# Graph attention with pairs of attends and a PSUM rotation of four banks

## The chip, the cores and the metric

The kernel runs on one core of one Trainium2 chip. Its metric is the device time of one execution, in microseconds (us). "Time" below is the median of several executions; the profile is one more execution, taken by the hardware profiler, and its span runs from the first to the last instruction of the core.

## The reference

x is 32 batches of 128 rows by 512 features, with one condition vector of 512 per batch. All in fp32:

```python
vcq = concat([v, q_exp], -1)                 # q_exp: the condition, or 0 where a row of v sums to 0
self_feat = vcq @ W_self.T + b_self
output = self_feat
for d in range(2):                           # the adjacency and its transpose
    A = (adj_f if d == 0 else swapaxes(adj_f, 1, 2))[:, :, :20, :]
    cond = A.sum(-1); vb = A @ w_bias + b_bias
    kv = self_feat[:, :20]
    qh = self_feat @ Wq[d].T + bq[d]; kh = kv @ Wk[d].T + bk[d]        # 16 heads of 32
    aff = where(cond > 0, qh . kh / sqrt(32), NEG) + vb
    w = softmax(aff, -1)                     # over the first 20 rows only
    output += (w @ kv) @ Wout[d] per head + bout[d]
return v + relu(output)
```

## The kernel before

The 32 batches are worked on in G = 8 groups of GB = 4. A prelude (the first 121 us) splits all weights into a high and a low part, so that each large product is three matmuls per slice of 128 features (`three_pass`, L428 to L435: high by high L432, high by low L433, low by high L434), and computes keys (`kT`) and projected values (`v_dram`) of all first 20 rows at once. Then a loop over g = 0 to 6 does, on all engines at once, the self features and queries of group n = g + 1 and the softmax attention of group g. Each engine has its own order of work, written out by hand; semaphores couple them.

**TensorE (PE)**, L629 to L666, in one turn of the loop: `self_features(n, 0)` (13 matmuls of 432 columns), `scores(g, 0)` for batches 0 and 1 (64 calls on tiles of 32 rows, 128 records in the trace), self features 1 to 3, `scores(g, 2)`, queries 0 and 1 (12 matmuls of 512 columns each), `attend(g, 0)`, queries 2 and 3, `attend(g, 1)`, queries 4 to 6, `attend(g, 2)`, query 7, `attend(g, 3)`. An attend (L566 to L583) multiplies the weights of a batch (`wT`) with its values (`v_bd`): 16 calls on tiles of 64 by 32, 32 records. It waits for `wt_done`, the turned weights of its batch, and for `sf_added`, since half of its output always goes to bank 7 (`out_ps`).

**PSUM banks.** Banks 0 to 3 are for the scores. The units of the list `MAIN` (sums, self features, queries, one bank per attend) rotate over the three banks of `RING`; `fresh(u)` (L504) makes a unit wait until the unit three before it in the list was read out (`main_freed`, L186). Bank 7 is outside the rotation.

**VectorE (DVE)**, L1086 to L1126: `turn_scores` (L965) brings scores from PSUM to `s`; `top` (L971) the maxima; `total` (L976) and `invert` (L981) the sums and reciprocals; `turn_weights` (L990) turns `w` to `wT` (two buffers, so it waits for the attend two batches before); `add_heads` (L998, L1000) adds an attend's output to `sf`, which is batch b's row of two alternating buffers; `self_low` (L954) makes the low part of the self features, which query 0 waits for; `mark` (L943) makes the one-hot rows that a group's self features need; `edge_count`, `edge_weight` (L911) and `edge_bias` make the mask and bias of a coming group.

**ScalarE (ACT)**, L815 to L847: `round_self` (L731) and `keep_self` (L738) read the self features, `fill_kv` (L725, L726) fills the first 20 rows of `sf` and `sf_hi` and waits until the results of the group before last have left that `sf` buffer; `exponent` (L768); `query_out` (L758); `clamp` (L751), which waits for `add_heads`; `round_x` (L708) and `sum_rows` (L714).

**GpSimd (POOL)**, L1303 to L1327: `add_comb` (L1225), `shift` (L1233) and `normalise` (L1242) of each batch's softmax, `result` (L1204) adding x, `x_low` (L1181) making the low part of the next group's x, which its first self features wait for, and `kv_low` (L1209).

**SyncE (SP)** issues every DMA, L384 to L424, in a queue of its own. `load_res` loads a batch's x for `result`; `x_res` has two slots, so it waits for the store of two batches before.

The chain of one batch's softmax is then: scores, turn_scores, add_comb, top, shift, exponent, total, invert, normalise, turn_weights, attend, add_heads, clamp, result, store. The last group is done in finer parts (L649 to L666, L1127 to L1174).

Of the kernel before, what the change touches and what calls it, by code (L numbers as in the profile page):

```python
# [17 lines left out]
def cond_gat_kernel(nc, xkT, xrT, xT, condT, member, adj, WvO, WqqT, b_self, w_bias, b_bias, WqT, bq, WkT, bk,  # L18
# [15 lines left out]
    with ExitStack() as ctx:  # L34
# [53 lines left out]
        x_tok = sb("x_tok", [P, GB, F])  # L88

# [3 lines left out]
        out_ps = bank[7]  # L93
# [8 lines left out]
        xres_full = [sem(f"xres_full{k}") for k in range(2)]  # L102
        stored = [sem(f"stored{k}") for k in range(2)]
# [50 lines left out]
        RING = (6, 4, 5)  # L154
        MAIN = [("sum", 0, 0)] + [("self", 0, o) for o in range(FC)] + [("sum", 1, 0)] + [("query", 0, o) for o in range(HP)]
        for g in range(G - 2):
            n = g + 1
            MAIN += [("self", n, o) for o in range(FC)] + [("query", n, 0), ("query", n, 1), ("heads", g, 0), ("query", n, 2),
                                                           ("query", n, 3), ("heads", g, 1), ("query", n, 4), ("query", n, 5),
                                                           ("query", n, 6), ("heads", g, 2), ("query", n, 7), ("heads", g, 3)]  # L160
        MAIN += [("self", G - 1, o) for o in range(FC)] + [("query", G - 1, 0), ("query", G - 1, 1), ("heads", G - 2, 0)]
        MAIN += [("query", G - 1, o) for o in range(2, 4)]
        MAIN += [("heads", G - 2, 1)] + [("query", G - 1, o) for o in range(4, 10)] + [("heads", G - 2, 2)]
        MAIN += [("query", G - 1, o) for o in range(10, 12)] + [("heads", G - 2, 3)]
        MAIN += [("query", G - 1, o) for o in range(12, 16)] + [("heads", G - 1, 0), ("heads", G - 1, 1)]
# [17 lines left out]
        def main_bank(u):  # L183
            return bank[RING[MAIN.index(u) % 3]]

        def main_freed(u):  # L186
            kind, g, o = u
            if kind == "sum":
                return onehot_done, g + 1
            if kind == "heads":  # L190
                return sf_added, g * GB + o + 1
# [30 lines left out]
        def _(sp):  # L222
# [84 lines left out]
            def load_res(g, b):  # L307
                i = g * GB + b
                if i >= 2:
                    sp.wait_ge(stored[b % 2], i // 2 * 16)  # L310
                sp.dma_start(x_res[:, b % 2], xT[i]).then_inc(xres_full[b % 2], 16)

            def store(g, b):
                i = g * GB + b
                sp.wait_ge(result_done, i + 1)
                sp.dma_start(out[i], x_res[:, b % 2]).then_inc(stored[b % 2], 16)

            def store_part(k):
# [3 lines left out]
                             ).then_inc(stored[b % 2], 16)  # L322
# [61 lines left out]
            for g in range(G):  # L384
                n = g + 1
                if g > 0:
                    store(g - 1, 3)
                    load_res(g, 0)
                    load_res(g, 1)
                    if n < G:  # L390
                        load_values(n)
                if g + 3 < G:
                    load_tokens(g + 3)
# [5 lines left out]
                if n < G:  # L399
                    load_res(g, 2)  # L400
                if n + 2 < G:
                    load_raw(n + 2, 0)
                    load_raw(n + 2, 1)
# [5 lines left out]
                if n < G:  # L409
                    load_res(g, 3)  # L410
# [12 lines left out]
            for k in range(2):  # L423
                sp.wait_ge(stored[k], 16 * (G * GB // 2 + 1))  # L424

        @block.tensor
        def _(pe):
# [76 lines left out]
            def fresh(u):  # L504
                i = MAIN.index(u)
                if i >= 3:
                    old = MAIN[i - 3]
                    pe.wait_ge(*main_freed(old))
                    if old[0] == "self":
                        pe.wait_ge(sf_kept, old[1] * FC + old[2] + 1)  # L510
                else:
# [54 lines left out]
            def attend(g, b):  # L566
                i = g * GB + b
                own = fresh(("heads", g, b))
                pe.wait_ge(wt_done, i + 1)
# [4 lines left out]
                if i > 0:  # L574
                    pe.wait_ge(sf_added, i)
                for hp in range(HP):
                    f = hp // 2 % 2
                    for e in range(2):
                        rows, to = slice((e ^ f) * 2 * MP, ((e ^ f) + 1) * 2 * MP), (hp % 2 * 2 + e) * DH
                        mm = nc.tensor.matmul((out_ps if f else own)[to:to + DH, hp // 4 * N:(hp // 4 + 1) * N],  # L580
                                              v_bd[g % 2][rows, b, hp, :], wT[i % 2][rows, head_slot(hp), :],
                                              start=True, stop=True)
                mm.then_inc(pv_done, 1)  # L583
# [45 lines left out]
            for g in range(G - 1):  # L629
# [18 lines left out]
                attend(g, 3)  # L648
            g, n = G - 2, G - 1  # L649
            for o in range(4, HP + 1):  # L650
# [3 lines left out]
            attend(g, 2)  # L654
            queries(n, HP + 2)
            queries(n, HP + 3)
            attend(g, 3)
# [4 lines left out]
            attend(n, 0)  # L662
            scores_part(1)
            attend(n, 1)
# [4 lines left out]
        def _(act):  # L669
# [145 lines left out]
            for g in range(G - 1):  # L815
                n = g + 1
                if g > 0:
                    clamp(g - 1, 3)
# [4 lines left out]
                self_out(n, 2)  # L823
                exponent(g, 0)
                self_out(n, 3)
# [6 lines left out]
                clamp(g, 0)  # L832
                exponent(g, 2)
                query_out(n, 2)
# [595 lines left out]
```

## Time and profile before

| | |
|---|---|
| time, median of 3 executions | 418.98 us (418.35 to 419.1) |
| the profiled execution, its own time | 421.31 us |
| its span | 418.8 us, so 2.5 us lie around it |
| granted TensorE clock, mean | 0.986 |
| DMA | 55.00 MB in 38704 packets, 131 GB/s |

In a timeline row the columns are the start from the beginning of the span, the duration (both us), engine, line, operation, output and input, shapes, count, and in brackets how long the engine had been idle before it and what ended that. PEld is TensorE's weight loading, which runs beside its matmuls. "issue" is idle time in which nothing that the profile shows was waited for. Ends of matmuls are modelled, so starts are used. A row with a count merges several instructions: its duration runs from the first start to the last end.

### The profile page before, as it was taken

The numbers are of one execution on the slowest core, as the hardware profiler recorded it, in microseconds if no ns is written. First come the engines' busy times: TensorE is split into PE (matmuls) and PEld (weight loads), VectorE is DVE, ScalarE is ACT, GpSimd is POOL, SyncE is SP. The second block draws the span as 40 slices with busy tenths as digits, with TensorE's granted clock in tenths as the row PEclk, the third lists the DMA queues.
The fourth block names the chain that finished last, engine by engine and source line by source line (L and its number), as shares of the span: only waits on it lengthen the run. The fifth ranks groups of instructions, "written<-read, shape, count | busy, mean of one in ns | idle before, by whom it ended". The sixth has DMA issues, their size and how long they took to land.

```text
span 418.8 us, 11263 instructions
## 1 busy us (share of the span) xinstructions
PE 403.0 (96%) x4808; PEld 338.0 (81%) x4808; DVE 285.0 (68%) x402; ACT 203.3 (49%) x352; POOL 241.3 (58%) x191
## 2 busy tenths in 40 slices
PE   6999999999999999999999999999999999989973
PEld 5889998897888778877877797778778877879862
DVE  2467427316307886889688968886886889687687
ACT  5238375352455544645454555545544633444241
POOL 5343009420306972796379467927882796478695
PEclk9899999999999999999999999999999999999996
DMA  7870096643164045434463446355444601321125
GB/s 228 277 265 15 6 307 192 190 147 113 42 177 109 7 136 144 156 123 133 150 193 115 120 117 195 100 150 147 143 139 132 170 32 56 101 69 52 55 77 175
DMA packets 38704, 55.00 MB, mean 131 GB/s; under 512 B 9712, under 2 KB 23280, under 8 KB 38008
## 3 DMA queue, kind: packets, MB, share of 16 engines
q1 hardware_dynamic: 38656, 54.31, 43.0%
q8 instruction: 37, 0.61, 0.6%
q14 instruction: 11, 0.09, 0.1%
HBM read 41.96 MB, written 11.02 MB: 127 GB/s over the span
## 4 chain that ended last, share of the span: by engine, by line
PE 72%; POOL 11%; DVE 7%; issue 4%; DMA 3%; ACT 2%; SPq 1%; POOLq 0%; DVEq 0%
PE psum L432 22%; PE psum L434 20%; PE psum L433 20%; PE psum L561 4%; POOL s L1225 4%; PE psum L580 3%; POOL x_res L1204 2%; POOL s L1233 1%; DMA stage<-in_WvO_dram 1%; POOL w L1242 1%; POOL kv_lo L1216 1%; PE psum L530 1%; DMA out_dram<-x_res 1%; DVE adj_b L911 1%; DVE wT L990 1%
## 5 line engine op out<-in xcount | busy, mean ns | idle before, releaser
L432 PE MATMUL psum<-sf_hi,wq_hi 128*128 128x512 f32 (+1 forms) x288 | 109.0, 378 | 1.2 <-DVE sf_lo L954 1.1
L433 PE MATMUL psum<-sf_lo,wq_hi 128*128 128x512 f32 (+1 forms) x288 | 105.5, 366 | 0.0
L434 PE MATMUL psum<-sf_hi,wq_lo 128*128 128x512 f32 (+1 forms) x288 | 105.2, 365 | 0.0
L758 ACT ACTIVATE qT<-psum,bq_c 128x512 f32<-128x512 f32 (+1 forms) x72 | 45.8, 638 | 71.2 <-PE psum L434 71.2
L432 PEld LDWEIGHTS psum<-sf_hi,wq_hi 128*128 128x128 f32 x288 | 54.2, 188 | 16.5 <-issue 5.2
L1181 POOL TENSOR_TENSOR x_lo<-x_raw,x_hi 128x864 fp32r<-128x864 f32 x16 | 39.0, 2435 | 45.8 <-ACT x_hi L708 45.8
L434 PEld LDWEIGHTS psum<-sf_hi,wq_lo 128*128 128x128 f32 x288 | 54.3, 189 | 9.0
L433 PEld LDWEIGHTS psum<-sf_lo,wq_hi 128*128 128x128 f32 x288 | 54.3, 189 | 7.9
L1204 POOL TENSOR_TENSOR x_res<-sf,x_res 128x512 f32<-128x512 f32 x30 | 38.6, 1287 | 37.8 <-ACT sf L751 24.3
L1242 POOL TENSOR_TENSOR w<-s,t_red 128x640 f32<-128x640 f32 x30 | 38.3, 1277 | 32.1 <-DVE t_red L981 32.1
L965 DVE STREAM_TRANSPOSE s<-psum 128x1024 f32<-128x1024 f32 x30 | 36.7, 1227 | 28.6 <-PE psum L561 28.6
L1225 POOL TENSOR_TENSOR s<-s,comb 128x640 f32<-128x640 f32 x30 | 46.7, 1558 | 5.2 <-DVE s L965 4.9
L432 PE MATMUL psum<-x_hi,wv_hi 128*128 128x432 f32 x128 | 47.3, 369 | 0.0
L434 PE MATMUL psum<-x_hi,wv_lo 128*128 128x432 f32 x128 | 45.9, 359 | 0.0
L433 PE MATMUL psum<-x_lo,wv_hi 128*128 128x432 f32 x128 | 45.8, 358 | 0.0
L954 DVE SCALAR_TENSOR_TENSOR sf_lo<-psum,bself_c,sf_hi 128x432 fp32r<-128x432 f32 x32 | 21.2, 662 | 28.4 <-ACT sf_hi L731 20.6
L1233 POOL TENSOR_TENSOR s<-s,t_red 128x640 f32<-128x640 f32 x30 | 38.0, 1278 | 0.4 <-DVE t_red L971 0.4
L751 ACT ACTIVATE sf<-sf 128x512 f32<-128x512 f32 x30 | 18.9, 631 | 37.7 <-DVE sf L1000 37.7
L990 DVE STREAM_TRANSPOSE wT<-w 128x1024 f32<-128x1024 f32 x30 | 36.6, 1222 | 0.8 <-POOL w L1242 0.8
L971 DVE TENSOR_REDUCE t_red<-s 128x32 f32<-128x640 f32 x30 | 24.5, 818 | 11.7 <-POOL s L1225 11.2
L738 ACT ACTIVATE sf<-psum,bself_c 128x432 f32<-128x432 f32 x32 | 19.7, 620 | 23.7 <-PE psum L530 17.4
L768 ACT ACTIVATE s<-s 128x640 f32<-128x640 f32 x30 | 22.1, 736 | 18.5 <-POOL s L1233 18.4
(115 smaller groups left out, 763.6 us busy)
## 6 DMA issues: line engine op xcount, KB each, us to landing
x_res<-in_xT_dram SPq DMA_DIRECT2D x30, 256.0 KB, 2.9
out_dram<-x_res SPq DMA_DIRECT2D x30, 256.0 KB, 3.4
x_raw<-in_xrT_dram SPq DMA_DIRECT2D x16, 432.0 KB, 4.0
x_tok<-in_xrow_dram SPq DMA_DIRECT2D x6, 864.0 KB
adj_a<-in_adj_dram SPq DMA_DIRECT2D x8, 440.0 KB, 4.0
adj_b<-in_adj_dram SPq DMA_DIRECT2D x8, 440.0 KB, 4.6
v_dram<-v_out SPq DMA_DIRECT2D x20, 128.0 KB, 2.5
v_bd<-v_dram SPq DMA_DIRECT2D x32, 80.0 KB
```

What stands on the lines that cost most here:

```text
L432: nc.tensor.matmul(ps, a_hi(c), b_hi(c), start=(c == 0), stop=False)
L433: nc.tensor.matmul(ps, a_hi(c), b_lo(c), start=False, stop=False)
L434: mm = nc.tensor.matmul(ps, a_lo(c), b_hi(c), start=False, stop=(close and c == FC - 1))
L758: nc.scalar.activation(qT[:, hp, toks], main_bank(("query", g, o))[:, 0:toks.stop - toks.start], ACT.Identity, bias=bq_c[:, hp:hp + 1]).th ...
L965: nc.vector.transpose(s[i % 3][:].rearrange("p a m -> p (a m)"), aff[b % 2].rearrange("p a n -> p (a n)")).then_inc(s_done, 1)
L971: nc.vector.tensor_reduce(t_red[i % 3][:], s[i % 3][:, :, 0:M], AX_X, ALU.max).then_inc(s_maxed, 1)
L990: nc.vector.transpose(wT[i % 2][:].rearrange("p h n -> p (h n)"), w[i % 2][:].rearrange("p a m -> p (a m)")).then_inc(wt_done, 1)
L1181: nc.gpsimd.tensor_tensor(x_lo[:, :, cols], x_raw[:, h], x_hi[:, :, cols].bitcast(F32), ALU.subtract).then_inc(x_split, 1)
L1204: nc.gpsimd.tensor_tensor(slot, sf[g % 2][:, :, b, :].rearrange("p (c q) n -> p q c n", q=2), slot, ALU.add).then_inc(result_done, 1)
L1225: nc.gpsimd.tensor_tensor(view, view, comb[g % 2][:, b, :].rearrange("p (q m) -> p q m", q=NB).unsqueeze(1).broadcast_to([P, HP, NB, M]), ...
L1233: nc.gpsimd.tensor_tensor(s[i % 3][:, :, 0:M], s[i % 3][:, :, 0:M], t_red[i % 3][:].unsqueeze(2).broadcast_to([P, HP * NB, M]), ALU.subtra ...
L1242: nc.gpsimd.tensor_tensor(w[i % 2][:, :, 0:M], s[i % 3][:, :, 0:M], t_red[i % 3][:].unsqueeze(2).broadcast_to([P, HP * NB, M]), ALU.mult). ...
```

## The change

Two attends are done as one block: `attend(g, (0, 1))` comes after query 3, `attend(g, (2, 3))` after query 6, and query 7 after it. Their outputs share two banks (batch 0 or 2 in columns 0 to 255, batch 1 or 3 in columns 256 to 511), which are units of `MAIN`; bank 7 joins the rotation, which has four banks. In group 6 batches 0 and 1 are a pair after query 4, batches 2 and 3 are done alone; in group 7 nothing is paired. `x` for the results has four slots (`x_more` is new, 4 KB a partition, over memory of the prelude). On the other engines add_heads and clamp follow the pairs and further entries are moved: the third self feature's rounding ahead of the first exponent (ACT), `mark` from before the first `total` to behind the last `turn_weights` (DVE), `x_low` and `result` behind the softmax steps (POOL), `load_tokens`, `load_res`, `store` and `load_raw` (SP).

```diff
+        x_more = sb("x_more", [P, 2, FC, N])
+        def res_slot(b):
+            return x_res[:, b] if b < 2 else x_more[:, b - 2]
...
-        RING = (6, 4, 5)
+        RING = (6, 4, 5, 7)
+        EARLY = 5
+        ALONE = [(G - 2, 2), (G - 2, 3), (G - 1, 0), (G - 1, 1)]
...
+            MAIN += [("self", n, o) for o in range(FC)] + [("query", n, o) for o in range(4)] + both_heads(g, 0)
+            MAIN += [("query", n, o) for o in range(4, 7)] + both_heads(g, 2) + [("query", n, 7)]
...
+        def heads_place(g, b, f):
+            if (g, b) in ALONE:
+                return main_bank(("heads", g, b, f))[:, 0:2 * N]
+            side = b % 2
+            return main_bank(("heads", g, b - side, f))[:, side * 2 * N:(side + 1) * 2 * N]
...
             for g in range(G):
                 n = g + 1
+                if g + 3 < G:
+                    load_tokens(g + 3)
                 if g > 0:
-                    store(g - 1, 3)
                     load_res(g, 0)
                     load_res(g, 1)
+                    store(g - 1, 3)
                     if n < G:
+                        load_res(g, 2)
                         load_values(n)
-                if g + 3 < G:
-                    load_tokens(g + 3)
+                        load_res(g, 3)
+                else:
+                    load_res(0, 2)
+                    load_res(0, 3)
...
                 if n + 2 < G:
                     load_raw(n + 2, 0)
-                    load_raw(n + 2, 1)
...
                 store(g, 1)
-                if n < G:
-                    load_res(g, 3)
+                if n + 2 < G:
+                    load_raw(n + 2, 1)
...
-            def attend(g, b):
+            def attend(g, batches):
+                b = batches[0]
                 i = g * GB + b
-                own = fresh(("heads", g, b))
-                pe.wait_ge(wt_done, i + 1)
+                for f in range(2):
+                    fresh(("heads", g, b, f))
+                pe.wait_ge(wt_done, i + len(batches))
...
-                if i > 0:
-                    pe.wait_ge(sf_added, i)
...
+                for b in batches:
+                    for hp in range(HP):
...
+                mm.then_inc(pv_done, len(batches))
...
-                queries(n, 0)
-                queries(n, 1)
-                attend(g, 0)
-                queries(n, 2)
-                queries(n, 3)
-                attend(g, 1)
                 if n == G - 1:
                     break
+                for o in range(4):
+                    queries(n, o)
+                attend(g, (0, 1))
                 for o in range(4, 7):
                     queries(n, o)
-                attend(g, 2)
+                attend(g, (2, 3))
                 queries(n, 7)
-                attend(g, 3)
             g, n = G - 2, G - 1
-            for o in range(4, HP + 1):
+            for o in range(EARLY):
+                queries(n, o)
+            attend(g, (0, 1))
+            for o in range(EARLY, HP + 1):
                 queries(n, o)
             scores(n, 0)
...
```

The three hand-written orders of one turn of the loop, after the change (entries in their new order):

```python
# ACT
round_self(n, 0); fill_kv(n); keep_self(n, 0); self_out(n, 1); self_out(n, 2); round_self(n, 3)
exponent(g, 0); keep_self(n, 3); exponent(g, 1); round_x(n+1, 0); round_x(n+1, 1)
query_out(n, 0); query_out(n, 1); query_out(n, 2); exponent(g, 2); query_out(n, 3); sum_rows(g+3, 0)
exponent(g, 3); query_out(n, 4); clamp(g, 0); sum_rows(g+3, 1); query_out(n, 5); clamp(g, 1)
sum_rows(g+3, 2); query_out(n, 6); sum_rows(g+3, 3); query_out(n, 7); clamp(g, 2); clamp(g, 3)
# DVE
turn_scores(g, 0); self_low(n, 0); turn_scores(g, 1); top(g, 0); self_low(n, 1); top(g, 1)
self_low(n, 2); self_low(n, 3); total(g, 0); invert(g, 0); total(g, 1); turn_scores(g, 2)
turn_weights(g, 0); invert(g, 1); turn_scores(g, 3); top(g, 2); turn_weights(g, 1)
total(g, 2); invert(g, 2); top(g, 3); edge_count(n+1, 0); add_heads(g, 0); add_heads(g, 1)
total(g, 3); invert(g, 3); turn_weights(g, 2); turn_weights(g, 3); mark(n+1); edge_weight(n+1, 0)
edge_bias(n+1, 0); add_heads(g, 2); add_heads(g, 3)
edge_count(n+1, 1); edge_weight(n+1, 1); edge_bias(n+1, 1)
# POOL
add_comb(g, 0); add_comb(g, 1); kv_low(n); shift(g, 0); shift(g, 1); normalise(g, 0)
add_comb(g, 2); normalise(g, 1); shift(g, 2); add_comb(g, 3); normalise(g, 2); shift(g, 3)
x_low(n+1, 0); normalise(g, 3); result(g, 0); result(g, 1); x_low(n+1, 1); result(g, 2); result(g, 3)
```

In the last turn (g = 6) the order on ACT after query 4 is exponent 3, clamp 0, clamp 1, query 5 and on; on DVE both add_heads come behind `top(g, 3)`.

## Rows read from the trace of the kernel before

**Rows 1.** The page: busy time, share of the span and instructions of each engine.
```profile
PE 403.0 (96%) x4808; PEld 338.0 (81%) x4808; DVE 285.0 (68%) x402; ACT 203.3 (49%) x352; POOL 241.3 (58%) x191
```
**Rows 2.** Busy time by stretch, one turn (columns: length, PE, PEld, DVE, ACT, POOL, clock, DMA).
```profile
239.30:278.60 39.30, 39.30 (x541) 31.92 (x533) 31.59 (x44) 20.65 (x37) 26.87 (x19) 1.00 0.49 139
```
**Rows 3.** Timeline of PE around one attend: a query's first and last matmul, the attend, the next query.
```profile
256.38 0.39 PE L432 MATMUL psum<-sf_hi,wq_hi 128*128 128x512 f32 x1
...
258.88 0.39 PE L434 MATMUL psum<-sf_hi,wq_lo 128*128 128x512 f32 x1
259.20 0.67 PE L580 MATMUL psum<-wT,v_bd 64*32 64x128 f32 x32
259.79 0.50 PE L432 MATMUL psum<-sf_hi,wq_hi 128*128 128x512 f32 x1
260.13 0.40 PE L433 MATMUL psum<-sf_lo,wq_hi 128*128 128x512 f32 x1
```
**Rows 4.** Timeline of PEld: blocks of 128 and 64 small matmuls, and what follows them.
```profile
251.74 1.58 PEld L561 LDWEIGHTS psum<-qT,kT 32*20 32x20 f32 x128 [0.29 <-issue]
253.53 0.19 PEld L432 LDWEIGHTS psum<-sf_hi,wq_hi 128*128 128x128 f32 x1 [0.21 <-DVE sf_lo L954]
...
397.86 0.85 PEld L595 LDWEIGHTS psum<-qT,kT 32*20 32x20 f32 x64
398.92 0.19 PEld L432 LDWEIGHTS psum<-sf_hi,wq_hi 128*128 128x128 f32 x1 [0.21 <-issue]
```
**Rows 5.** Timeline of PEld: its longer waits from 121 us to the last group.
```profile
214.23 0.19 PEld L432 LDWEIGHTS psum<-sf_hi,wq_hi 128*128 128x128 f32 x1 [0.55 <-DVE sf_lo L954]
...
371.40 0.19 PEld L432 LDWEIGHTS psum<-sf_hi,wq_hi 128*128 128x128 f32 x1 [0.21 <-issue]
...
375.70 0.53 PEld L580 LDWEIGHTS psum<-wT,v_bd 64*32 64x32 f32 x32 [1.36 <-issue]
...
383.34 0.19 PEld L432 LDWEIGHTS psum<-sf_hi,wq_hi 128*128 128x128 f32 x1 [0.30 <-DVE sf L1000]
...
387.84 1.55 PEld L561 LDWEIGHTS psum<-qT,kT 32*20 32x20 f32 x125
```
**Rows 6.** Groups of instructions by line and shape, 180 to 375 us (count, busy us, mean ns, idle before).
```profile
L758 ACT ACTIVATE qT<-psum,bq_c 128x512 f32<-128x512 f32 x39 | 26.7, 685 | 36.0 <-PE psum L434 36.0
L1204 POOL TENSOR_TENSOR x_res<-sf,x_res 128x512 f32<-128x512 f32 x20 | 25.8, 1289 | 30.4 <-ACT sf L751 16.9 <-DMA x_res<-in_xT_dram 13.4
L1242 POOL TENSOR_TENSOR w<-s,t_red 128x640 f32<-128x640 f32 x20 | 25.5, 1277 | 22.6 <-DVE t_red L981 22.6
L1233 POOL TENSOR_TENSOR s<-s,t_red 128x640 f32<-128x640 f32 x20 | 25.4, 1279 | 0.0
L990 DVE STREAM_TRANSPOSE wT<-w 128x1024 f32<-128x1024 f32 x20 | 24.5, 1225 | 0.0
L976 DVE TENSOR_REDUCE t_red<-s 128x32 f32<-128x640 f32 x20 | 16.1, 807 | 4.0 <-ACT s L768 3.3
L768 ACT ACTIVATE s<-s 128x640 f32<-128x640 f32 x20 | 14.7, 737 | 13.9 <-POOL s L1233 13.9
L751 ACT ACTIVATE sf<-sf 128x512 f32<-128x512 f32 x20 | 12.7, 633 | 27.6 <-DVE sf L1000 27.6
L981 DVE RECIPROCAL t_red<-t_red 128x32 f32<-128x32 f32 x19 | 6.5, 344 | 0.5
```
**Rows 7.** Timeline of POOL: the two x_low of one turn.
```profile
256.75 2.06 POOL L1181 TENSOR_TENSOR x_lo<-x_raw,x_hi 128x864 fp32r<-128x864 f32 x1
...
267.96 2.92 POOL L1181 TENSOR_TENSOR x_lo<-x_raw,x_hi 128x864 fp32r<-128x864 f32 x1
```
**Rows 8.** Timeline of DVE: the edge_weight beside the second of them.
```profile
267.41 1.54 DVE L911 TENSOR_TENSOR adj_a<-adj_a,wb_r 128x880 f32<-128x880 int32 x1
```
**Rows 9.** Timeline of DVE in the last turn: the total of the third batch.
```profile
379.72 0.82 DVE L976 TENSOR_REDUCE t_red<-s 128x32 f32<-128x640 f32 x1 [0.35 <-ACT s L768]
```
**Rows 10.** Timeline of ACT in the last turn: two reads of half queries, merged.
```profile
379.59 0.82 ACT L758 ACTIVATE qT<-psum,bq_c 128x256 f32<-128x256 f32 x2
```

More of the change, by code:

```diff
@@ L190, in main_freed @@
             if kind == "heads":
-                return sf_added, g * GB + o + 1
+                return sf_added, g * GB + o + (1 if (g, o) in ALONE else 2)
             if kind == "part":
@@ L422, in _ @@
                 store_part(k)
-            for k in range(2):
-                sp.wait_ge(stored[k], 16 * (G * GB // 2 + 1))
+            for b in range(GB):
+                sp.wait_ge(stored[b], 16 * (G if b < 2 else G + 1))
         @block.tensor
@@ L505, in fresh @@
                 i = MAIN.index(u)
-                if i >= 3:
-                    old = MAIN[i - 3]
+                if i >= 4:
+                    old = MAIN[i - 4]
                     pe.wait_ge(*main_freed(old))
@@ L573, in attend @@
                         pe.wait_ge(bout_full, 16 * 8)
-                if i > 0:
-                    pe.wait_ge(sf_added, i)
[L576 to L583, printed above, removed]
+                for b in batches:
+                    for hp in range(HP):
+                        f = hp // 2 % 2
+                        for e in range(2):
+                            rows, to = slice((e ^ f) * 2 * MP, ((e ^ f) + 1) * 2 * MP), (hp % 2 * 2 + e) * DH
+                            mm = nc.tensor.matmul(heads_place(g, b, f)[to:to + DH, hp // 4 * N:(hp // 4 + 1) * N],
+                                                  v_bd[g % 2][rows, b, hp, :], wT[b % 2][rows, head_slot(hp), :],
+                                                  start=True, stop=True)
+                mm.then_inc(pv_done, len(batches))
             def scores_part(f):
@@ L661, in _ @@
                 queries(n, o)
-            attend(n, 0)
+            attend(n, (0,))
             scores_part(1)
-            attend(n, 1)
+            attend(n, (1,))
             for k in range(4):
@@ L831, in _ @@
                 query_out(n, 1)
-                clamp(g, 0)
+                query_out(n, 2)
                 exponent(g, 2)
-                query_out(n, 2)
+                query_out(n, 3)
                 if g + 3 < G:
                     sum_rows(g + 3, 0)
-                query_out(n, 3)
                 if n + 1 == G:
@@ L840, in _ @@
                 exponent(g, 3)
-                clamp(g, 1)
-                for o in range(4, 7):
-                    query_out(n, o)
-                    if g + 3 < G:
-                        sum_rows(g + 3, o - 3)
+                query_out(n, 4)
+                clamp(g, 0)
+                if g + 3 < G:
+                    sum_rows(g + 3, 1)
+                query_out(n, 5)
+                clamp(g, 1)
+                if g + 3 < G:
+                    sum_rows(g + 3, 2)
+                query_out(n, 6)
+                if g + 3 < G:
+                    sum_rows(g + 3, 3)
+                query_out(n, 7)
                 clamp(g, 2)
-                query_out(n, 7)
+                clamp(g, 3)
             g, n = G - 2, G - 1
@@ L850, in _ @@
             exponent(g, 3)
+            clamp(g, 0)
             clamp(g, 1)
@@ L1087, in _ @@
                 n = g + 1
-                if g > 0:
-                    add_heads(g - 1, 3)
                 turn_scores(g, 0)
@@ L1097, in _ @@
                 self_low(n, 3)
-                if n + 1 < G:
-                    mark(n + 1)
                 total(g, 0)
@@ L1107, in _ @@
                 top(g, 2)
-                add_heads(g, 0)
                 turn_weights(g, 1)
@@ L1115, in _ @@
                 edge_count(n + 1, 0)
-                edge_weight(n + 1, 0)
+                add_heads(g, 0)
                 add_heads(g, 1)
-                turn_weights(g, 2)
-                edge_bias(n + 1, 0)
                 total(g, 3)
                 invert(g, 3)
+                turn_weights(g, 2)
+                turn_weights(g, 3)
+                mark(n + 1)
+                edge_weight(n + 1, 0)
+                edge_bias(n + 1, 0)
+                add_heads(g, 2)
+                add_heads(g, 3)
                 edge_count(n + 1, 1)
-                add_heads(g, 2)
-                turn_weights(g, 3)
                 edge_weight(n + 1, 1)
@@ L1127, in _ @@
             g, n = G - 2, G - 1
+            add_heads(g, 0)
             add_heads(g, 1)
@@ L1312, in _ @@
                 normalise(g, 0)
-                if n + 1 < G:
-                    x_low(n + 1, 0)
                 add_comb(g, 2)
@@ L1317, in _ @@
                 shift(g, 2)
-                result(g, 0)
                 add_comb(g, 3)
@@ L1322, in _ @@
                 if n + 1 < G:
+                    x_low(n + 1, 0)
+                normalise(g, 3)
+                result(g, 0)
+                result(g, 1)
+                if n + 1 < G:
                     x_low(n + 1, 1)
-                result(g, 1)
-                normalise(g, 3)
-                if n + 1 < G:
                     result(g, 2)
+                    result(g, 3)
             g, n = G - 2, G - 1
```

61 lines of the change are left out of this document (28 added, 33 removed).

## The prediction

> **What bounds the kernel.** I read the page's busy times first: PE 403.0 of 418.8 us, far ahead of DVE with 285.0 [rows 1]. Busy time of pipelined matmuls proves little, so next the busy times by stretch: in a whole turn of the loop, 239.3 to 278.6 us, PE is busy all 39.3 us at clock 1.00, while DVE has 31.6, POOL 26.9 and ACT 20.7 [rows 2]. Then PE's timeline at matmul grain, to see whether 39.3 us is all work. Inside a query the matmuls start (258.88 - 256.38)/11 = 0.2273 us apart. Around an attend they do not: from the last matmul before it to the second one after it pass 260.13 - 258.88 = 1.25 us, where two steps would take 0.45. So an attend costs **0.80 us** of PE, though it is only 32 small matmuls [rows 3]. Its starts are spread over 0.67 us less the length of the last one, 0.27: 0.40/31 = **0.0129 us** each. So 32 of them are 0.41 us of the 0.80, and about **0.39 us is a fixed price of going into and out of the small tiles**. The longer blocks tell the same: 128 scores take 253.53 - 251.74 = 1.79 us from their first start to the next large matmul, 64 take 1.06, an attend's 32 take 0.59 [rows 3, 4]. From 32 to 128 that is 0.0125 a matmul, from 32 to 64 it is 0.0147.
>
> Last I looked for real waits of PE behind the prelude. There are few: query 0 of one group waits 0.55 us on the weight queue instead of 0.21; in the last turn the first attend comes after 1.36 us of idle, against 0.29 ahead of a score block, and a half query waits for add_heads [rows 4, 5]. So before the last turn PE's own work sets the pace, and only fewer PE microseconds, or a new wait, can change the time.
>
> **The change, part by part.**
>
> 1. Pairing. Turns 0 to 5 pair two times, the last turn once. A pair of 64 small matmuls costs 0.80 + 32 x 0.0129 = 1.21 us where two attends cost 1.60: 0.39 saved. Bounds: if each of the 32 extra cost the full 0.59/32 = 0.0184, the pair would save 0.21; at 0.0125 it saves 0.40. The block of 64 that the trace has is between (0.0147: 0.33), but in another tile shape. I take 0.38. **12 x 0.38 = 4.6 us** in turns 0 to 5, bounds 2.5 and 4.8.
>
> The Trainium skill (TensorE: Matmul & The Clock Gate, "Wait — 56ns, not 53.3ns?") says that matmul starts are never closer than about 25 ns. By that rule an attend's 32 are 0.80 us, all of its cost, and pairing saves nothing of the 4.6. The rows contradict it for these tiles: starts 12.9 ns apart, and 128 of them through in 1.79 us where the rule asks 3.2 [rows 3, 4].
>
> 2. The one wait for sf_lo beyond its usual 0.21 us was 0.34 longer. The third self feature is now rounded before the first exponent instead of behind it, which takes an exponent of 0.74 us out of its way [rows 5, 6]. **0.3 us**, bounds 0 and 0.3.
>
> 3. Do the pairs wait? I walk the new orders through the turn at 239.3, by mean durations [rows 6] less 0.05 to 0.1 of overlap between neighbours. Query 0 starts at 253.53; the first pair is due 48 steps and 0.2 later, at 264.65, query 4 at 265.7, the second pair at 274.1, query 7 at 275.1, the next self features at 277.9. For the first pair, turn_weights of batch 1 gets 0.7 us earlier, since add_heads no longer stands ahead of it. For the second pair: query 2 is through PE at 262.0, query_out 0.6, exponent 0.7, total and invert 1.1: 264.5; normalise 2 and shift 3 to 267.0; exponent 3 to 267.7; total, invert to 268.9; POOL does x_low in between (267.0 to 269.05, 2.06 [rows 7]); normalise 3 to 270.3, turn_weights 3 to **271.5, against 274.1 due**. Slack 2.6 us; nothing is late.
>
> 4. What is moved past the POOL queue: x_low(n+1, 1) now comes last before the results of batches 2 and 3, and the next self features wait for it. Query 5 is through at 271.4; query_out, clamp 1: 272.65; result 1, 1.3: 273.95; x_low, 2.06 to 2.92 [rows 6, 7]: **276.0 to 276.9, against 277.9 due**. Slack 1.0 to 1.9 us. This is the tightest place.
>
> 5. DVE. edge_bias(n+1, 1) now ends the turn where add_heads(g, 3) did. mark, both edge parts and two add_heads behind turn_weights take some 10.5 us from 271.5, to 282.0 (an estimate: seven instructions of edge work of 0.2 to 1.9 us each, mark and four halves of add_heads); the next turn's first scores are there at about 277.9 + 4.7 = 282.6. At worst they are read 0.5 us late, in front of a chain with the slacks above. Priced at nothing; the cover is those slacks.
>
> 6. Rotation of four and no fixed bank. A unit waits for the fourth before it. The nearest case is query 6, which needs add_heads(g, 1): pair's end at 265.7, two add_heads, done by 267.8; query 6 starts at 271.2. Nothing. The wait for sf_added, ahead of every attend, goes; it was not late. Each pair has one more `fresh`, satisfied.
>
> 7. Four x slots. POOL's result waited 13.4 us in all for x [rows 6]. PE never did, so this is worth nothing by itself; it lets results 2 and 3 end 1.3 us earlier than before, ahead of fill_kv. The SP queue has the same transfers. load_raw(n+2, 1) now stands behind store(g, 1) and the first spread of comb, so it is issued up to 5 us into the next turn; round_x asks for it 15 us in. Covered, as load_tokens and load_values are, by half a turn or more.
>
> 8. The last turn, in the frame of before. Half queries start 0.12 apart (36 matmuls and the block's price fill 383.34 to 387.84 [rows 5]). Five queries from 371.4 [rows 5] end at 378.8; turn_weights 1, no longer behind add_heads, is ready at about 378.6: the old 1.1 us wait goes. The pair ends at 379.8, query 5, 6 to 382.8. Query 7 needs both add_heads: total 2 starts at 379.72 as before [rows 9], invert, top, two add_heads: 383.0. Scores of the last group need query 7 read out: invert 2 at 380.9, normalise, shift 3 to 383.4, exponent 3 to 384.15, two clamps to 385.25, three half query_outs at 0.41 [rows 10] to 386.5. So scores start at 386.6 instead of 387.84: **1.2 us earlier**, its pair's 0.38 included. Bounds: 0 (a new wait eats it) and 2.1 (PE alone). Behind it the orders of the last group stay, and all hangs on these scores, so the gain reaches the end.
>
> **Sum.** 4.6 + 0.3 + 1.2 = 6.1 us. The profiled execution took 421.31 us, 2.5 of them around its span, and lies 2.3 above the median; I take the 6.1 from both: a span of 412.7, and from the median 418.98 - 6.1 = **412.9 us**.
>
> **Rivals.**
>
> A, the extra matmuls are dear (0.0184 each): 12 x 0.21 + 0.3 + 1.1 = 3.9, so **415.1 us**. For it: the block of 64 is dearer than a straight line. Against: 128 in 1.79. Chance 0.12. The case by the skill's 25 ns, nothing from the pairs, gives 418.98 - 1.3 = 417.7; chance 0.03.
>
> B, small new waits: a pair or query 0 waits some 0.3 to 0.5 us in each turn, because weights or self features arrive late when DVE's queue is longer. 6 x 0.4 = 2.4 given back, **415.3 us**. For it: DVE has under 8 us of air in a turn [rows 2], and everything stands in fixed orders. Against: the 2.6 us. Chance 0.10.
>
> C, **slower**: x_low(n+1, 1) becomes the bound. It decides once x_low ends later than 277.9, so with over 1.0 to 1.9 us more than I reckon; to lose to the kernel before, each of six turns must stall over 6.1/6 = 1.0 us, so x_low must be 2 to 3 us late. At 1.4 us of stall a turn: 412.9 + 8.4 = **421.3 us**. For it: DVE and POOL do disturb each other. x_low took 2.92 beside edge_weight, which began 0.55 earlier, and 2.06 elsewhere [rows 7, 8], and edge_weight now lies near result 1. Against: even one more 0.9 leaves slack. Chance 0.05. The Trainium skill (SBUF — State Buffer, "Who interferes with whom") has the two fully block each other for a whole instruction; the 2.92 agrees with that. By it result 1 would wait for the end of edge_weight and x_low would end near 277.2, still in time.
>
> D, the saving is real but PE was not the only clock: turn by turn, something else holds 39.3 us. It would be **within 0.2%**, 418.9 us. Against: no other engine is busy over 32 of 39.3. Chance 0.05.
>
> The forecast itself has 0.65.
>
> **Range and chances.** About 0.2% (0.8 us) is what a measurement of this kernel can tell from no change. The bounds of the parts alone give savings of 2.5 to 7.2, so 411.8 to 416.5, which also takes in A and B. I give 411.6 to 416.4. C and D lie outside. Faster by over 0.2%: the forecast, A, the 25 ns case and B, 0.90; same 0.05, slower 0.05.
>
> **What would show it.** A turn of 38.5 to 38.6 us instead of 39.3; 64 records of the attend line in a merged block, with about 1.0 us from their first start to the next large matmul; no attend with an idle time over 0.4 before it, in the last turn too; query 0 waiting 0.21 everywhere; the wait of result for x gone. Wrong would be: a block of 64 near 1.2 us (A), waits of weight loading for wT, sf_lo or qT beyond the usual (B), waits of the first self features for x_lo (C), or a turn still at 39.3 (D).

## The result and the profile after

The changed kernel took **412.77 us** (412.64 to 412.78, 4 runs), the kernel before 419.04 us (418.35 to 420.89, 4 runs of the same comparison): ratio 0.9843, 95% interval 0.9806 to 0.988. That is 6.3 us faster; forecast were 6.1 us and 412.9 us. The span of the profiled execution is 410.2 us, 8.6 less than before.

The 8.6 us are not all the change's. The first wait of a query for its features ended at 99.34 us in the profile of before; after, at 96.17, and in the nine profiled executions of the experiments at 95.9 to 97.6, eight of them under 96.7. One of them is the kernel before with nothing but its x slots changed (e7, 96.16 us), so the 3.2 us by which the prelude was longer in the one profiled execution of before are not a matter of the change. From the first score block to the end, which leaves the prelude out, it is 294.9 us before and 289.5 after: **5.4 us**. In the run of the kernel before with four x slots (below; 418.59 us) the same stretch is 295.0 us. The remaining 0.9 us between these 5.4 and the 6.3 of the medians is not traced to anything here.

The page of the changed kernel, to be held against [rows 1], and its busy times by stretch, against [rows 2]: two whole turns from score block to score block (columns as there).

```profile
PE 397.3 (97%) x4808; PEld 338.7 (83%) x4808; DVE 289.6 (71%) x402; ACT 201.3 (49%) x352; POOL 247.1 (60%) x191
```

```profile
159.42:198.08 38.66, 38.66 (x534) 32.17 (x533) 32.05 (x43) 20.39 (x36) 27.70 (x20) 1.00 0.48 143
...
314.74:353.40 38.66, 38.66 (x533) 32.13 (x532) 32.27 (x44) 17.96 (x28) 27.68 (x20) 1.00 0.38 113
```

A turn, taken from the start of one group's first score block to the next, has gone from 39.28 us to 38.66, at clock 1.00, and PE still fills it. Why is in PE's timeline around a pair; the rows answer to [rows 3]:

```profile
259.62 0.39 PE L450 MATMUL psum<-sf_hi,wq_lo 128*128 128x512 f32 x1
259.94 1.16 PE L599 MATMUL psum<-wT,v_bd 64*32 64x128 f32 x64
261.03 0.50 PE L448 MATMUL psum<-sf_hi,wq_hi 128*128 128x512 f32 x1
261.36 0.40 PE L449 MATMUL psum<-sf_lo,wq_hi 128*128 128x512 f32 x1
```

From the last large matmul before the pair to the second after it pass 1.74 us, less two steps 1.29. Two attends cost 1.60. A pair saves **0.31 us**, not 0.38: its first start to the next large matmul is 1.09 us where a single attend's is 0.59, so the 32 further matmuls cost 0.0156 each. The single starts in the trace show where this comes from. They come in bursts of eight, 0.133 us from the first burst to the second and 0.109 from each to the next, in single attends and in pairs alike. So 32 further matmuls are four bursts, 0.44 us; and in the last burst of a pair the eight starts spread over 0.10 us, where in the last burst of a single attend it is 0.05.

The weight loading's waits, against [rows 5]: no query 0 of the turns waits longer than the usual 0.21, the first attend of the last turn has only 0.28 before it, and the scores of the last group are new in the list.

```profile
372.35 0.91 PEld L599 LDWEIGHTS psum<-wT,v_bd 64*32 64x32 f32 x64 [0.28 <-issue]
373.51 0.19 PEld L448 LDWEIGHTS psum<-sf_hi,wq_hi 128*128 128x128 f32 x1 [0.25 <-ACT qT L776]
379.88 1.59 PEld L579 LDWEIGHTS psum<-qT,kT 32*20 32x20 f32 x128 [0.56 <-ACT qT L776]
```

Where the 5.4 us came from, by starts of score blocks: the six turns 236.0 to 232.7 us, 3.4 less (12 pairs at 0.31 are 3.7, the old wait of one query 0 is 0.3, and in two turns of this execution a score block was held up, 0.25 and 0.4 us, for nothing that the profile shows); from the last turn's first scores to those of the last group 27.9 to 26.5, 1.4 less; from there to the end 31.0 to 30.3, 0.6 less, of which 0.4 is a gap inside a score block that the profile of before happened to have.

### The profile page after: what moved, and what is told of

It reads as the page before. It is cut to its first block, busy times and chain, and to the rows that moved or that the text cites. A ratio compares the mean times of both kernels' runs of the same rounds, so it can differ in the third digit from the quotient of the medians.

```text
span 410.2 us, 11258 instructions
## 1 busy us (share of the span) xinstructions
PE 397.3 (97%) x4808; PEld 338.7 (83%) x4808; DVE 289.6 (71%) x402; ACT 201.3 (49%) x352; POOL 247.1 (60%) x191
## 4 chain that ended last, share of the span: by engine, by line
PE 89%; POOL 5%; DVE 2%; ACT 1%; issue 1%; DMA 1%; SPq 0%; POOLq 0%
PE psum L448 26%; PE psum L450 25%; PE psum L449 25%; PE psum L579 6%; PE psum L599 4%; PE psum L548 2%; POOL kv_lo L1239 1%; DMA xk_raw<-in_xkT_dram 1%; PE psum L498 1%; POOL w L1265 1%; POOL xk_lo L1294 1%; POOL s L1256 1%; PE psum L614 1%; POOL w L1287 1%; DVE t_red L1000 0%
## 5 line engine op out<-in xcount | busy, mean ns | idle before, releaser
L1204 POOL TENSOR_TENSOR x_lo<-x_raw,x_hi 128x864 fp32r<-128x864 f32 x16 | 33.1, 2069 | 46.2 <-ACT x_hi L726 46.2
L1265 POOL TENSOR_TENSOR w<-s,t_red 128x640 f32<-128x640 f32 x30 | 38.3, 1276 | 26.5 <-DVE t_red L1005 26.0
L1227 POOL TENSOR_TENSOR x_more<-sf,x_more 128x512 f32<-128x512 f32 x14 | 22.8, 1645 | 16.7 <-ACT sf L769 16.7
L579 PE MATMUL psum<-qT,kT 32*20 32x128 f32 x1920 | 28.6, 273 | 0.4 <-ACT qT L776 0.4
L749 ACT ACTIVATE sf_hi<-psum,bself_c 128x432 fp32r<-128x432 f32 x32 | 19.7, 616 | 17.6 <-PE psum L548 17.6
```

What stands on the lines that cost most here:

```text
L579: mm = nc.tensor.matmul(aff[k][to:to + M, f, cols], kT[j * MP:(j + 1) * MP, hp, (i + k) * M:(i + k + 1) * M], qT[j * MP:(j + 1) * MP, hp, ...
L1204: nc.gpsimd.tensor_tensor(x_lo[:, :, cols], x_raw[:, h], x_hi[:, :, cols].bitcast(F32), ALU.subtract).then_inc(x_split, 1)
L1265: nc.gpsimd.tensor_tensor(w[i % 2][:, :, 0:M], s[i % 3][:, :, 0:M], t_red[i % 3][:].unsqueeze(2).broadcast_to([P, HP * NB, M]), ALU.mult). ...
```

## The experiments

Each ran beside the kernel before on the same chip: its median was 418.96 us beside e1 to e4, 418.81 beside e5 to e8 and 420.2 beside e9. The changed kernel's own median, 412.77 us, is from the comparison above (before: 419.04), so "over the changed kernel" carries some tenths of a microsecond of uncertainty. Differences are read from the medians and, where they are small, from the length of turns in the trace.

**What is the fixed price?** A query's first large matmul is done once more: between the halves of each pair (e1), or directly behind the pair (e2). Its result is overwritten by the query itself. The edit, condensed:

```diff
 for b in batches:
+    if pair and b == batches[1]:      # e1
+        ps = fresh(("query", g + 1, 4 if b == 1 else 7))
+        nc.tensor.matmul(ps, wq_hi[:, 0, 0:P], sf_hi[:, 0]..., start=True, stop=True)
     for hp in range(HP):
...
 mm.then_inc(pv_done, len(batches))
+# e2: the same matmul here
```

> The changed kernel with one more large matmul (a query's first, done once more) between the two halves of each of the 12 pairs of turns 0 to 5. Theory (going from large tiles to small and back has a fixed price of about 0.3 us, the pair saves it once): 12 x (0.23 + 0.31) = 6.5 us slower than the changed kernel, and 3.7 us slower than the next run, which has the same extra matmul behind the pair. Rival (the price of an attend is its waits and its 32 matmuls, not the change of tile): 12 x 0.23 = 2.7 us slower than the changed kernel and equal to the next run.

> The same extra large matmul, directly behind each of the 12 pairs, where the next query's large matmuls stand anyway. Both theories: 12 x 0.23 = 2.7 us slower than the changed kernel, 415.5 us. It is the control of the run before.

Measured: e1 418.78 us (ratio to before 0.9987, 0.9965 to 1.0008), e2 415.56 us (0.9891, 0.986 to 0.9921). By their medians the same matmul costs 3.2 us more in the middle than at the edge, 0.27 for each of the 12 pairs; the turns in the traces tell it without the preludes. Six turns are 238.5 us in e1 (39.75 each) and 234.65 in e2 (39.11 each): 0.64 a turn, **0.32 us for each interrupted block**. e2's turn is 0.45 over 38.66, two steps of 0.227. The weight loading of e1 around one pair:

```profile
262.46 0.40 PEld L607 LDWEIGHTS psum<-wT,v_bd 64*32 64x32 f32 x32 [0.35 <-issue]
263.06 0.19 PEld L587 LDWEIGHTS psum<-sf_hi,wq_hi 128*128 128x128 f32 x1 [0.20 <-issue]
263.49 0.40 PEld L607 LDWEIGHTS psum<-wT,v_bd 64*32 64x32 f32 x32 [0.25 <-issue]
264.09 0.19 PEld L448 LDWEIGHTS psum<-sf_hi,wq_hi 128*128 128x128 f32 x1 [0.20 <-issue]
```

No semaphore stands between the halves that was not long there, and still the weight loading idles on either side of the one large matmul. The wait is not on another engine, then, but on the change itself; whether it is that of the tile or that of the operands' type (fp32r in the large matmuls, fp32 in the small ones), e1 can't tell and the next run does. The Trainium skill (TensorEngine Tiling (Array Packing), "Key Properties") says that a change of tiling mode drains TensorE; the trace agrees, at about 0.3 us for out and back.

**Is it large against small, or any change?** e3 puts one small matmul of the scores' kind (tile of 32 rows) between the halves (tiles of 64 rows), writing a corner of a bank that the next query overwrites. It stands where e1 had its large matmul, and its operands are fp32 like those of the attends.

```diff
+ nc.tensor.matmul(ps[0:M, 0:N], kT[0:MP, 0, 0:M], qT[0:MP, 0, 0:N], start=True, stop=True)
```

> A single small matmul on a tile of 32 rows (as the scores use) between the halves of each of the 12 pairs, whose own tiles have 64 rows. If only large against small matters: 2 records more of 0.013 us, 12 x 0.03 = 0.3 us slower than the changed kernel. If any change of tile shape has the price: 12 x 0.3 = 3.7 us slower or more.

Measured: 417.99 us (0.9962, 0.994 to 0.9984), 5.2 over the changed kernel; turns of about 39.47 us, 0.8 longer, 0.4 a pair.

```profile
262.08 0.40 PEld L608 LDWEIGHTS psum<-wT,v_bd 64*32 64x32 f32 x32 [0.35 <-issue]
262.68 0.11 PEld L588 LDWEIGHTS psum<-qT,kT 32*20 32x20 f32 x2 [0.20 <-issue]
263.00 0.40 PEld L608 LDWEIGHTS psum<-wT,v_bd 64*32 64x32 f32 x32 [0.21 <-issue]
263.59 0.19 PEld L448 LDWEIGHTS psum<-sf_hi,wq_hi 128*128 128x128 f32 x1 [0.20 <-issue]
```

Two records, 0.02 us of issue, cost 0.42 us: from the first half's start to the next large matmul it is 1.51 where the whole pair has 1.09. So the change of tile has the price by itself, between two small shapes and with one type of operand too. Putting attends next to scores would then save little; no run here did that.

**How much of the gain is the pairs?** e4 keeps all of the change but puts a query between the halves of each pair of turns 0 to 5 (the list `MAIN` follows; not shown).

```diff
-                for o in range(4):
+                for o in range(3):
                     queries(n, o)
-                attend(g, (0, 1))
-                for o in range(4, 7):
+                attend(g, (0, 1), 3)        # query 3 between the halves
+                for o in range(4, 6):
                     queries(n, o)
-                attend(g, (2, 3))
+                attend(g, (2, 3), 6)        # query 6 between the halves
                 queries(n, 7)
```

> The changed kernel with the pairs of turns 0 to 5 undone on PE alone: query 3 stands between the halves of the first pair and query 6 between those of the second; banks, waits of the other engines and all other orders stay. Theory: 12 x 0.31 = 3.7 us slower than the changed kernel, so 416.5 us and turns of 39.3 us. Rival (the gain of the turns comes from the other moves): under 1 us slower.

Measured: 417.72 us (0.9963, 0.9939 to 0.9988), 4.95 over the changed kernel. Turns are 39.53 us, 0.87 longer. Twice 0.32 of it is the tiles; the rest, 0.22, is a small wait in every turn ahead of the first half of the second pair, which now comes one query earlier. It asks for the turned weights of both batches; in the turn of the rows below the last turn_weights ends at 268.89:

```profile
262.53 0.40 PEld L601 LDWEIGHTS psum<-wT,v_bd 64*32 64x32 f32 x32 [0.35 <-issue]
...
269.00 0.43 PEld L601 LDWEIGHTS psum<-wT,v_bd 64*32 64x32 f32 x32 [0.57 <-issue]
```

So the pairs of the turns are worth some 3.8 us of the 6.3, and without them hardly 1.3 are left: e4 still has the last turn's gain, and gives some of it back in the new waits.

**The moved rounding.** e5 puts the third self feature's rounding on ACT back behind the first exponent.

```diff
-                round_self(n, 3)
                 exponent(g, 0)
+                round_self(n, 3)
                 keep_self(n, 3)
```

> The changed kernel with the third self feature's rounding on ACT put back behind the first exponent, nothing else. Theory (this move takes the exponent out of the way of query 0): in the profile of the changed kernel the first shift ends at 246.9 and that rounding starts at 246.74, so it would start about 0.8 us later, and query 0 would wait some 0.1 to 0.3 us in each turn: 1 to 2 us slower than the changed kernel, waits for sf_lo in the weight queue above 0.21. Rival (the move was worth nothing once the pairs are in): same time within 0.3 us.

Measured: **416.96 us** (0.9956, 0.9939 to 0.9973), 4.2 over the changed kernel, more than twice what was expected. Query 0 waits for it in turns 1 to 6, 4.3 us beyond the usual 0.21 in all; two of the six rows, and ACT and POOL ahead of the second:

```profile
210.91 0.19 PEld L448 LDWEIGHTS psum<-sf_hi,wq_hi 128*128 128x128 f32 x1 [0.78 <-DVE sf_lo L978]
250.27 0.19 PEld L448 LDWEIGHTS psum<-sf_hi,wq_hi 128*128 128x128 f32 x1 [0.94 <-DVE sf_lo L978]
```

```profile
248.10 0.74 ACT L786 ACTIVATE s<-s 128x640 f32<-128x640 f32 x1 [1.67 <-POOL s L1256]
248.74 0.60 ACT L749 ACTIVATE sf_hi<-psum,bself_c 128x432 fp32r<-128x432 f32 x1
```

```profile
244.43 1.57 POOL L1248 TENSOR_TENSOR s<-s,comb 128x640 f32<-128x640 f32 x1 [0.91 <-DVE s L989]
245.96 0.88 POOL L1232 TENSOR_TENSOR sf_lo<-sf,sf_hi 128x320 fp32r<-128x320 f32 x1
246.79 2.50 POOL L1256 TENSOR_TENSOR s<-s,t_red 128x640 f32<-128x640 f32 x2
```

ACT stands 1.67 us before the exponent, for the first shift on POOL, with the rounding queued behind it. And on POOL kv_low (L1232), which the change moved behind the add_combs, now stands ahead of that shift. e9 takes e5 and puts kv_low back ahead.

```diff
+                kv_low(n)
                 add_comb(g, 0)
                 add_comb(g, 1)
-                kv_low(n)
```

> The kernel of the run with the late rounding (4.2 us slower than the changed one, query 0 waiting 0.94 us in six turns), with kv_low on POOL ahead of the first two add_combs again, as in the kernel before. Theory: kv_low, 0.88 us between add_comb 1 and shift 0, is what made the first exponent late, and the early rounding only covers it; without it the exponent ends 0.8 us earlier, query 0 waits 0.2 to 0.3 us, and the time is within 1 us of the changed kernel's 412.8 us. Rival (the exponent is late for another reason, the results that stand ahead of fill_kv): the time stays near 417 us.

Measured: 413.14 us (0.9831, 0.9798 to 0.9865), 0.4 over the changed kernel by the medians and level with it by the ratios to before (0.9843), and no query 0 of its turns waits beyond the usual. So in the new order kv_low's place is what makes the exponent too late, and the early rounding covers it. Its place alone would not do it: in turn 0 of e5, with the same order, query 0 does not wait. There nothing of a group before is left over, and DVE starts turning the scores of batch 1 at 3.63 us into the turn. In the later turns, with edge_bias and results 2 and 3 of the group before in the way, it is about 5.0, in e9 too. It takes both, the late start and kv_low, to keep query 0 waiting.

**The four slots for x.** e7 gives them to the kernel before and changes nothing else; e6 takes them from the changed kernel (two slots, loads and their places in the queue as before).

```diff
# e6, on the changed kernel
-            return x_res[:, b] if b < 2 else x_more[:, b - 2]
+            return x_res[:, b % 2]
...
+                if b >= 2:
+                    sp.wait_ge(stored[b - 2], (g + 1) * 16)
+                elif g > 0:
+                    sp.wait_ge(stored[b + 2], g * 16)
```

> The kernel before with four slots for x and their loads early in the queue, nothing else. Both theories: PE has no wait for x to lose, so the time is that of the kernel before within 0.5 us, while POOL's 13.4 us of waits for x go. If it is over 1 us faster, part of the change's gain is the slots'.

> The changed kernel with two slots for x again, each load waiting for the store two batches before and standing in the queue as in the kernel before. The prediction's price (no PE wait was for x, so the slots are worth nothing by themselves): within 1 us of the changed kernel. Rival (in the new order results 2 and 3 come together, and the store of result 1 stands behind a spread of comb that waits for DVE, so result 3 and fill_kv come about 5 us late): POOL's next add_comb starts some 3.6 us late, query 0 and the second pair wait, 1 to 2.5 us a turn, 6 to 15 us slower.

Measured: e7 418.59 us against 418.81 (0.9997, 0.9976 to 1.0018), no difference, and POOL's waits for x, 13.4 us in [rows 6], are gone from its list. e6 **439.35 us** (1.0502, 1.0456 to 1.0548), 26.6 over the changed kernel. Rows of e6, PE's weight loading, POOL and ACT in one turn:

```profile
215.15 1.58 PEld L578 LDWEIGHTS psum<-qT,kT 32*20 32x20 f32 x128 [2.15 <-DVE s L988]
218.95 0.19 PEld L447 LDWEIGHTS psum<-sf_hi,wq_hi 128*128 128x128 f32 x1 [2.21 <-DVE sf_lo L977]
```

```profile
253.88 1.29 POOL L1226 TENSOR_TENSOR x_res<-sf,x_res 128x512 f32<-128x512 f32 x1 [5.19 <-DMA x_res<-in_xT_dram]
255.13 1.58 POOL L1247 TENSOR_TENSOR s<-s,comb 128x640 f32<-128x640 f32 x1
```

```profile
255.26 0.81 ACT L742 ACTIVATE sf<-sf_kv 128x320 f32<-128x320 f32 x1 [6.77 <-POOL x_res L1226]
```

Result 3 waits 5 us for its x, and behind it in POOL's order stand the next group's add_combs, in ACT's order fill_kv and the self features. PE then waits twice a turn, for turned scores and for query 0's features, some 2 us each beyond the usual.

That is not all of it. Two turns of e6 with nearly the same two waits (columns as in [rows 2]), and PE's steps in the first of them behind the second wait:

```profile
203.66:247.76 44.10, 40.35 (x533) 33.28 (x532) 32.52 (x45) 20.18 (x36) 26.83 (x20) 0.96 0.44 126
247.76:290.31 42.55, 38.78 (x533) 32.13 (x532) 31.33 (x44) 20.09 (x36) 27.64 (x20) 1.00 0.44 131
```

```profile
221.25 0.63 PE L449 MATMUL psum<-sf_hi,wq_lo 128*128 128x512 f32 x1
221.68 0.63 PE L447 MATMUL psum<-sf_hi,wq_hi 128*128 128x512 f32 x1
...
224.07 0.39 PE L447 MATMUL psum<-sf_hi,wq_hi 128*128 128x512 f32 x1
224.30 0.39 PE L448 MATMUL psum<-sf_lo,wq_hi 128*128 128x512 f32 x1
```

With the clock at 1.00 the turn is 42.55 us, 3.9 over 38.66, and that is the two waits. The other turn is 1.55 longer: after PE had stood still twice, the granted clock fell to its lower level, 1.2 GHz, from 220.43 to 223.80 us, and the steps of a query went from 0.227 to 0.43 us. It fell in four of the five turns with waits (0.96, 0.96, 0.92 and 0.92 over the turn) and in the last turn (0.94), for 3.4 us at a time or for 6.8 (0.92), in none of the changed kernel's turns; together some 8 of the 30 us by which this execution's span is longer. The mean clock of e6's four executions is 0.960 to 0.977, and the lower it is, the longer the time (442.08 to 438.60 us). The expectation's rival, 6 to 15 us, had the late result right, but gave PE 1 to 2.5 us a turn: it had the waits too small (3.9) and the clock not at all.

**The last turn's clamps.** e8 puts two clamps behind the reading of queries 5 to 7.

```diff
                 exponent(g, 3)
-                clamp(g, 0)
-                clamp(g, 1)
-                for o in range(5, HP + 3):
+                for o in range(5, HP):
                     query_out(n, o)
+                clamp(g, 0)
+                clamp(g, 1)
+                for o in range(HP, HP + 3):
+                    query_out(n, o)
```

> The changed kernel with the two clamps of the last turn behind the reading of queries 5 to 7 on ACT instead of ahead of it. The scores of the last group wait 0.56 us for that reading where 0.29 is usual. Theory: they start 0.3 us earlier against query 0 of the last group and the end follows, 0.3 us faster, too little for the time to show and for the trace to read. Rival: results 0 and 1 of group 6 come later and push POOL's add_comb of the last group, 0.5 us slower.

Measured: 412.73 us (0.9855, 0.9826 to 0.9884), the changed kernel's time. From the last turn's first scores to the last group's it is 379.55 - 353.50 = 26.05 us instead of 26.48, so 0.4 us is gained there and the last attend begins 0.3 us earlier in the span, though this execution began its scores 0.1 later. Its span is 410.9, where those of the changed kernel's four runs are 410.2 to 411.0. It is not a faster kernel that a measurement can tell.

## Why the prediction was right, and where it was not

**Bound and mechanism (first part, step 1): right.** PE's own work set the pace, a block of small matmuls has a fixed price, and a pair pays it once. e1 against e2 shows it by itself, e4 shows it as part of the change. Only the size was off: 0.38 forecast, 0.31 measured by the pair, 0.32 by e1. The term that was mis-sized is the step of a further small matmul. I took 0.0129 from the spread of the starts in a block of 32; 32 further ones cost 0.0156 each. A spread over 31 starts counts three of the four gaps between bursts of eight; by the bursts a matmul takes 0.109/8 = 0.0136 us, and the wider last burst does the rest. The block of 64 in [rows 4] had said 0.0147, and the prediction named it and set it aside for another tile shape. It was the nearest row and the better guide. Twelve times 0.07 is 0.8 us too much.

**Step 2, the early rounding: priced at 0.3 us, worth 4.2 by e5.** The working looked only at what it removes from the old trace. It left out that kv_low was moved between add_comb and shift, which step 4 should have priced with the other moves on POOL: 0.88 us on the way to the first exponent, which the early rounding has to cover in every turn but the first. e9 shows the two belong together: with both undone the time is 0.4 us from the changed kernel's. Net, the two moves gave what step 2 had said, the missing wait of one query 0.

**Step 3 and 4, the slacks: right.** In the turn whose scores start at 236.99 the last turn_weights ends at 267.1 and the second pair starts at 269.4: 2.3 us, forecast 2.6. x_low ends at 272.09 and the self features start at 273.40: 1.3 us, forecast 1.0 to 1.9. e4 shows how near the first of these is: with that half one query earlier, PE waits 0.2 us for it. Rival C did not come true; that DVE and POOL hold each other up did show, below.

**Step 5, DVE: right for PE, a little short in size.** Behind edge_bias, turn_scores starts 2.51 us after the score block's start, where with a free DVE it is 1.91 (turn 0): 0.6 us late, once 1.0, where 0.5 was the worst named. The slacks absorb it in the changed kernel; e5 shows that the one of query 0 is only there because of the early rounding.

**Step 6: right.** No wait of PE was for a bank, except small ones for qT in the last turn.

**Step 7, the slots: half right.** In the order of before they are worth nothing (e7), as priced. But "worth nothing by itself" says nothing on what they carry: in the new order, where results 2 and 3 stand together ahead of the next group's work on POOL, two slots cost 26.6 us (e6). The forecast number did not suffer, since the change brings both. It had also said that results 2 and 3 would end 1.3 us earlier, ahead of fill_kv. They did not: from the start of the self features, result 3 ends after 4.86 us instead of 5.04, and fill_kv starts after 4.95 instead of 5.14. The two results took 3.37 us instead of 2.55, beside DVE's edge work.

**Step 8, the last turn: 1.2 forecast, 1.4 measured to the scores of the last group**, with the old wait of the first attend gone and the new wait for qT named there. Another 0.2 to 0.6 follows behind them, part of it chance.

**The sum.** 4.6 + 0.3 + 1.2 = 6.1 was forecast. The trace gives 3.4 + 1.4 + 0.6 = 5.4, the medians 6.3. The pairs' surplus of 0.8 and the shortfall in the last turn nearly cancel, and the rest is what single executions differ by: the hold-ups inside score blocks, and preludes. So the hit to 0.1 us is luck; within 1 us it is the mechanism.

Rivals: A, dear extra matmuls, was the truth by nearly a half (0.0156, between 0.0129 and 0.0184). The case by the 25 ns of the Trainium skill (TensorE: Matmul & The Clock Gate, "Wait — 56ns, not 53.3ns?") is out: a block of 64 starts its matmuls (1.16 - 0.27)/63 = 14 ns apart. B, small new waits each turn, did not show; e5 and e6 show how it would have looked. D is out: turns went to 38.66 us.

## What to carry to other kernels

On an engine that is busy all the time, look at the starts around each change of tile: here going from large tiles to small and back costs 0.3 us beyond the small matmuls themselves, so blocks of the same small shape belong together, as long as their operands are all ready. When queues written by hand are reordered for that, the moves hold each other up: an early step on one engine may be there only because another engine's step was moved in front of its input, and buffers that were worth nothing in the old order may carry the new one. Price each against the new order, not the old trace, and price every row of the diff, also the ones that look idle. New waits on a busy TensorE can cost more than their own length: in e6 the granted clock fell behind them.

## What the runs showed of the hardware

DVE and POOL block each other for whole instructions, in both directions. Rows of the changed kernel, DVE and POOL:

```profile
267.85 1.07 DVE L935 TENSOR_TENSOR adj_a<-adj_a,wb_r 128x880 f32<-128x880 int32 x1
...
270.23 1.97 DVE L946 SCALAR_TENSOR_TENSOR comb_c<-comb_c,bb_r,count 128x80 f32<-128x80 f32 x1
```

```profile
268.11 1.96 POOL L1227 TENSOR_TENSOR x_res<-sf,x_res 128x512 f32<-128x512 f32 x1 [1.03 <-ACT sf L769]
270.03 2.06 POOL L1204 TENSOR_TENSOR x_lo<-x_raw,x_hi 128x864 fp32r<-128x864 f32 x1
```

edge_weight is first and takes 1.07 us; the result that starts inside it takes 1.96 instead of 1.29. It ends at 270.07, 1.15 us after edge_weight's end (268.92), so hardly any of its own 1.29 ran beside edge_weight. Then x_low is first, and a DVE instruction on 80 columns, 0.30 us elsewhere, lasts until x_low has ended, 1.97 us. The prediction took edge_weight's 1.54 in [rows 8] for its own time; it had waited for POOL too, and its own is 1.07. Both DVE instructions read two operands in SBUF. The Trainium skill (SBUF — State Buffer, "Who interferes with whom") says that such an instruction contends with a GpSimd one that reads SBUF, that the port pair they share is an exclusive lock, and that the order of issue decides which of the two blocks; the trace agrees, in both directions. In the changed kernel it made results 2 and 3 0.8 us longer and cost PE no time.

Three further things. Small matmuls of 64x32 tiles start in bursts of eight, 0.109 us apart, and a pair's 32 further ones cost 0.0156 us each. In e6, where PE waited some 2 us twice within 4 us of a turn, its granted clock fell from 2.4 to 1.2 GHz for 3.4 to 6.8 us in four of the five turns with such waits, and a step of a query went from 0.227 to 0.43 us. And one execution's prelude can be 3 us longer with the same code, so spans of single profiles are not to be compared across it.
